# A four-stage feed-forward pipeline on one Trainium2 core: the last steps of the pipeline get instruction lists of their own, and the mixture is handed over in halves

## Chip, cores and metric

The kernel runs on one core of a Trainium2 chip. The metric is the device time of one launch in microseconds (us), taken as the median of several runs; lower is better.

## What is computed

Eight sequences (batches) of 128 tokens with 512 features pass through four layers. Layer 0 is attention over a paged cache of 512 keys and 128 new ones (32 query heads, 8 key heads), followed by a quantised linear layer. The other three layers are per-batch adapters and mixtures. Cut to what matters around the change:

```python
x = x + L0_ffn(L0_cond(x))          # attention, then an 8-bit block-scaled linear layer
x = x + L1_ffn(L1_cond(x, ids1))    # y = x @ W[id].T; scores, top 16 of 64; (y @ A.T * gate) @ B.T * 2
x = x + L2_ffn(L2_cond(x, ids2))    # linear + low-rank adapter; then:
#   base = h @ base_w.T + base_b
#   hidden = h @ A.T (64 wide); probs = softmax(h @ router.T) (16 experts), top 2, normalised
#   delta = sum over e of combine[e] * (hidden @ B[e].T);  out = base + 0.5 * delta
x = x + L3_ffn(L3_cond(x, ids3))    # low-rank adapter, then one folded 128 x 512 weight
```

## The kernel before

Every engine has its own instruction list, written out in program order in one function `program`; engines meet only through semaphores. Matrix products are made in three passes (`product`, L1551 on): an operand is split into a high part, copied by ScalarE (`hi`), and a low part, subtracted by VectorE (`lo`), and each chunk takes the passes high*high, high*low and low*high, so that a product over 512 features is 12 matmuls. Products land in PSUM (eight banks, held as the tensors S, T, O and M). A matrix that stands with tokens on partitions is turned with transposes (`turn`, L1619) before it can be multiplied.

First comes attention, 64 steps of (head group, batch), up to about 1,190 us. Behind it stands the feed-forward part, which the change touches. It works batch by batch in a software pipeline with four stages. In pipeline step s, stage a works on batch s, stage b on batch s-1, stage c on batch s-2 and stage d on batch s-3. The loop `for s in range(1, NB + 3)` stands once in the list of ScalarE, once in VectorE's and once in TensorE's, each with its own hand-written order of the pieces; step 0 and the preparation of the weights stand ahead of it. The steps 8, 9 and 10 have no stage a any more, step 9 and 10 no stage b, step 10 no stage c.

- **Stage a** (`a_quantised`, `a_lin0`, `a_x1`, `a_w1`, `a_y`, `a_wr`, `a_wa`): the first layers. Its transposes and products use the PSUM banks `turned` and `lin` (both parts of S).
- **Stage b** (`b_gated`, `b_wb`, `b_x2`, `b_la`, `b_wx`): the gated product, the sum in `res`, the low-rank adapter `hb` of layer 2 and the expert logits. `b_wx` waits for the low part of `hb` (semaphore `h_lo`) ahead of its 12 matmuls with `wx`, though only the 3 matmuls with `lbx` read it.
- **Stage c** (`c_top`, `c_spread`, `c_wc`, `c_mix`, `c_we_first`, `c_we_second`): VectorE picks two experts and spreads the weighted hidden values into `msb` (in the trace `stage`, 128 x 1024). TensorE turns them with eight transposes into the banks `mix0` and `mix1` (both parts of T), ScalarE copies both to the high part of `pt`, VectorE subtracts both low parts, and TensorE makes two products of 12 matmuls with the expert weights `we`. Only when both halves of a step are through does the next engine start.
- **Stage d** (`d_x3`, `d_l3b`, `d_lora`, `d_ag`, `d_out`): the last layer, in `mix0` and `mix1` as well. Its result leaves `mix0` by VectorE's `d_out` into `osb` (semaphore `out_sb`) and goes to memory by a DMA. Since the mixture uses the same two banks, `c_mix` of TensorE waits for `out_sb` of the batch before.

Weights are prepared once: ScalarE makes the high part (`we_hi(0)`, `we_hi(1)` for the two halves of the expert weights, 128 x 2048 each, between the copies of pipeline step 1), VectorE the low part (`we_lo(0)`, `we_lo(1)`, also in step 1; `l3b_lo` in step 2 behind `a_lin0`). VectorE's list of step 1 has in this order: `a_lin0(1)`, `a_x1(1)`, `b_gated(0)`, `q_scale(2)`, `we_lo(0)`, `b_res(0)`, `a_y(1)`, `b_x2(0)`, `q_round(2)`, `we_lo(1)`, `b_top(1)`, `b_lora(0)`, `b_gate(1)`, `c_logits(0)`. Two counters tell how many weights have their high and their low part (`high`, `low`); `part(name)` is a weight's place in the list `WEIGHTS`. GpSimd gathers the adapter weights `raw` of the next batch and makes their low part (`split_w1`), and adds biases.

## Time and profile before

| | |
|---|---|
| median of 3 runs | 1501.78 us (1501.39 to 1502.65) |
| profiled execution, its own time | 1504.56 us |
| span of the trace in it | 1502.8 us |
| TensorE matmuls busy (PE) | 1421.4 us, 95% of the span |
| VectorE busy (DVE) | 1156.4 us, 77% |
| ScalarE busy (ACT) | 953.2 us, 63% |
| GpSimd busy (POOL) | 649.6 us, 43% |
| chain that ended last | PE 73%, DVE 17%, issue 4%, ACT 3%, POOL 2% |

The span is 1.8 us shorter than the execution's own time. In the page's 40 slices PE is busy at 8 or 9 tenths almost everywhere; only the first and the last slice fall to 4 and 7, and the granted clock is 9 tenths or more in all slices but the last, where it is 7. A slice is 37.6 us long, so a hole of a few microseconds doesn't show there and has to be looked for in the timeline. In a timeline row the number in brackets is the idle time of that engine just ahead, with what released it; a matmul group's duration runs from its first start to its last end. PEld are the weight loads, which run beside the matmuls. All banks of one PSUM tensor have one name in the trace, so `turned`, `lin`, `up` and `dbank` all read S, `mix0` and `mix1` read T, `zbank` O and `up_t` M.

### The profile page before, as it was taken

To read this page: it belongs to the slowest core of one execution; us is meant where nothing else is said; L and a number is where in the kernel's file an instruction comes from. 1 tells how busy PE (TensorE), PEld (TensorE's weight loads), DVE (VectorE), ACT (ScalarE), POOL (GpSimd) and SP (SyncE) were. 2 spreads that over 40 slices of the span, in tenths; PEclk is the share of its full clock that TensorE was granted. 3 is DMA by queue.
4 is the path that set the end of the run, shared out by engine and by line. 5 is a ranking of instruction groups with operands and counts; after the bars stand their busy time and mean duration, and the time that the engine had idled before them with its cause. 6 is when DMAs were issued, how large, how long until landed. Compare 5 with 4: busy or idle time off the path is not lost.

```text
span 1502.8 us, 24249 instructions
## 1 busy us (share of the span) xinstructions
PE 1421.4 (95%) x8130; PEld 1202.7 (80%) x8130; DVE 1156.4 (77%) x2776; ACT 953.2 (63%) x2344; POOL 649.6 (43%) x725
## 2 busy tenths in 40 slices
PE   4899999999999999999999999999899898999997
PEld 4688888888888888888888888888777665788875
DVE  7878777888787778778878887788799666777742
ACT  5777777777777777777777777777666433232210
POOL 5544454645464536544654455464432132242210
PEclk9999999999999999999999999999999999999997
DMA  4310210111120102011211021011002252112000
GB/s 145 130 33 29 71 57 29 57 44 63 33 74 30 56 29 71 29 57 34 73 57 36 29 71 57 29 57 31 27 29 99 68 203 75 43 43 71 15 14 15
DMA packets 25500, 83.09 MB, mean 55 GB/s; under 512 B 7184, under 2 KB 8080, under 8 KB 21152
## 3 DMA queue, kind: packets, MB, share of 16 engines
q0 software_dynamic: 13600, 42.48, 8.9%
q1 hardware_dynamic: 11152, 38.90, 7.4%
q8 instruction: 66, 1.08, 0.3%
q14 instruction: 58, 0.48, 0.1%
q10 hardware_dynamic: 624, 0.15, 0.0%
HBM read 79.41 MB, written 2.10 MB: 54 GB/s over the span
## 4 chain that ended last, share of the span: by engine, by line
PE 73%; DVE 17%; issue 4%; ACT 3%; POOL 2%; DMA 0%; DVEq 0%; SPq 0%; POOLq 0%; ACTq 0%
PE M L1559 17%; PE O L1613 14%; PE S L1578 11%; PE M L1813 10%; PE S L1559 7%; PE T L1600 5%; DVE prob L1082 4%; DVE pT L1072 4%; PE T L1901 2%; PE T L1890 1%; PE S L1566 1%; PE T L1559 1%; POOL kv_raw L544 1%; PE T L1619 1%; PE T L1566 1%
## 5 line engine op out<-in xcount | busy, mean ns | idle before, releaser
L544 POOL DMA_INDIRECT kv_raw<-in_kv,rows x256 | 280.5, 1096 | 125.7 <-issue 63.3
L1082 DVE CUSTOM_DVE_ANT_0 prob<-S,mask,rms 128x640 f32<-128x640 f32 x256 | 225.6, 882 | 140.2 <-PE S L1578 138.4
L1578 PE MATMUL S<-kT,qT 128*128 128x320 f32 x1536 | 277.1, 316 | 6.0 <-DVE kT L1411 4.2
L1578 PEld LDWEIGHTS S<-kT,qT 128*128 128x128 f32 x1536 | 236.5, 189 | 42.6 <-issue 30.9
L697 ACT ACTIVATE pT<-T 128x512 fp32r<-128x512 f32 x320 | 188.6, 590 | 123.9 <-PE T L1600 123.3
L611 POOL TENSOR_TENSOR vc<-kv_raw,vc 128x512 fp32r<-128x512 f32 x64 | 82.4, 1287 | 390.6 <-ACT vc L869 390.6
L1613 PE MATMUL O<-pT,vc 128*128 128x512 f32 x768 | 242.1, 423 | 3.5 <-DVE pT L1072 3.0
L1072 DVE TENSOR_TENSOR pT<-T,pT 128x512 fp32r<-128x512 f32 x320 | 220.7, 690 | 28.7 <-ACT pT L697 27.2
L722 ACT ACTIVATE prob<-prob,nbias 128x640 f32<-128x640 f32 x256 | 211.8, 828 | 22.9 <-DVE nbias L1082 15.9
L1813 PE MATMUL M<-wq,xT 128*128 128x512 f32 x768 | 205.0, 414 | 17.8 <-DVE wq L1013 12.7
L1600 PE MATMUL T<-ident,prob 128*128 128x128 f32 x1280 | 192.7, 273 | 2.1 <-DVE prob L1096 2.1
L1559 PE MATMUL M<-wo,oT 128*128 128x512 f32 x768 | 186.2, 391 | 0.0
L1813 PEld LDWEIGHTS M<-wq,xT 128*128 128x128 f32 x768 | 138.0, 193 | 46.7 <-DVE xT L1007 18.0
L1559 PEld LDWEIGHTS M<-wo,oT 128*128 128x128 f32 x768 | 144.2, 188 | 32.0
L1600 PEld LDWEIGHTS T<-ident,prob 128*128 128x128 f32 x1280 | 157.7, 141 | 12.4 <-DVE prob L1096 2.6
L1613 PEld LDWEIGHTS O<-pT,vc 128*128 128x128 f32 x768 | 125.5, 190 | 17.4 <-DVE pT L1072 6.3
L728 ACT ACTIVATE prob<-prob,rsum 128x640 f32<-128x640 f32 x128 | 105.5, 824 | 43.6 <-DVE rsum L1089 43.6
L1559 PEld LDWEIGHTS M<-wkv,xT 128*128 128x128 f32 x768 | 102.6, 194 | 9.5 <-ACT qs L877 3.8
L1559 PE MATMUL M<-wkv,xT 128*128 128x256 f32 x768 | 104.4, 287 | 3.4 <-ACT qs L877 3.4
L585 POOL TENSOR_TENSOR w<-raw,w 128x512 fp32r<-128x512 f32 x32 | 42.2, 1348 | 144.2 <-ACT w L732 144.2
L935 ACT ACTIVATE kT<-T 128x512 fp32r<-128x512 f32 x64 | 38.2, 597 | 69.6 <-PE T L1890 69.6
L637 POOL TENSOR_TENSOR rms<-msq,neg_half 128x5 f32<-128x5 f32 x64 | 78.4, 1225 | 5.0
(291 smaller groups left out, 2361.0 us busy)
## 6 DMA issues: line engine op xcount, KB each, us to landing
...
```

The costliest lines, as they stand in the source:

```text
L544: pool.indirect_dma_start(kv_raw[:, n.par, t, :], None, io["kv"], bass.IndirectOffsetOnAxis(ap=rows[:, n.c, t:t + 1], axis=0))\
L611: pool.tensor_tensor(vc[:, n.par, 1, :, :], kv_raw[:, n.par, :, P:2 * P], vc[:, n.par, 0, :, :].bitcast(F32), ALU.subtract).then_inc(z.v_l ...
L697: act.activation(pT[:, tile_buffer(n, i), 0, :], T[:, i % 2, :], ACT.Copy).then_inc(z.pt_hi, 1)
L722: act.activation(prob[:, n.par, h, :], prob[:, n.par, h, :], ACT.Exp, bias=nbias[:, n.par, h:h + 1], scale=-1.0, accum_out=lsum[:, n.par, ...
L728: act.activation(prob[:, n.par, h, :], prob[:, n.par, h, :], ACT.Copy, scale=rsum[:, n.par, h:h + 1]).then_inc(z.norm_act, 1)
L1072: dve.tensor_tensor(pT[:, tile_buffer(n, i), 1, :], T[:, i % 2, :], pT[:, tile_buffer(n, i), 0, :].bitcast(F32), ALU.subtract).then_inc(z. ...
L1082: dve.tensor_tensor_reduce(prob[:, n.par, h, :].rearrange("p (a k) -> p a k", a=2), S[:, h % 2, :, 0:HALF], mask[:, n.c, :].rearrange("p ( ...
L1559: ins = pe.matmul(out, stationary(a, k), moving(b, k), start=(first and i == 0), stop=(last and i == total - 1))
L1578: ins = pe.matmul(S[:, h % 2, half, 0:HALF], qT[:, a, h * P:(h + 1) * P], kT[:, b, half * HALF:(half + 1) * HALF], start=(a == 0 and b == ...
L1600: ins = pe.transpose(T[:, i % 2, h * P:(h + 1) * P], prob[:, n.par, h, t * P:(t + 1) * P], ident[:, :])
L1613: ins = pe.matmul(O[:, :], v[:, a, :], pT[:, tile_buffer(n, i), b, :], start=(i == 0 and a == 0 and b == 0), stop=(i == NT - 1 and a == 1))
L1813: ins = pe.matmul(M[:, :], xT[:, a, k, b1 * P:(b1 + 1) * P], wq[:, b, k, :], start=(k == 0 and i == 0), stop=(k == KC - 1 and i == 2))
```

## The change

1. **Own lists for the last steps.** The loops of ScalarE, VectorE and TensorE end behind step 7, and steps 8 to 10 are written out. On TensorE `d_l3b` and `c_wc` trade places in what was step 9, `c_mix` stands ahead of `d_ag`, and in step 8 `b_la` comes behind `c_we_second`. On VectorE `c_mix` comes ahead of `d_out`, `d_res` ahead of `b_lora`, and `c_spread(7)` ahead of `d_lora(6)`. ScalarE's order of these steps stays as it was.
2. **Other banks.** The mixture of batches 6 and 7 is turned into `turned` and `lin`, which stage a needs no more, so `c_mix` of these batches doesn't wait for `out_sb`; `d_x3` of the last two batches waits for it instead.
3. **Halves.** `mix_t`, `mix_hi` and `mix_lo` count halves for all batches: each engine starts on a half when the engine before has finished that half. `c_we_second` has a wait of its own.
4. **`b_wx`** waits for `h_lo` only ahead of the 3 matmuls with `lbx`, in all steps.
5. **Expert parts.** ScalarE's `we_hi(0)` stands behind `w1_hi(1)` ahead of the loop, `we_hi(1)` behind `wb_hi`. VectorE's `we_lo` stay at their places (`we_lo(0)` is written ahead of `c_mix`, which step 1 doesn't have). `l3b_lo` goes from behind `a_lin0(2)` to behind `q_round(3)` in step 2.

In the diff below the first `c_mix` is ScalarE's, the second VectorE's; `b_wx` and what follows is TensorE's.

```diff
-WEIGHTS = ("wc0", "wr", "wa", "wc1", "wc2", "wc3", "wx", "la", "lb", "wb", "we0", "we1", "ag", "l3b")
+HIGH_ORDER = ("wc0", "wr", "wa", "wc1", "wc2", "wc3", "wx", "la", "lb", "we0", "wb", "we1", "ag", "l3b")
+LOW_ORDER = ("wc0", "wr", "wa", "wc1", "wc2", "wc3", "wx", "la", "lb", "wb", "we0", "we1", "ag", "l3b")
...
+        mix_bank = lambda b, half: ([turned, lin] if b >= NB - 2 else [mix0, mix1])[half]
...
             def c_mix(b):
-                act.wait_ge(f.mix_t, b + 1)
                 act.wait_ge(f.d_done, b)
-                act.activation(pt[:, 0, 0:KC, :], in_chunks(mix0), ACT.Copy)
-                act.activation(pt[:, 0, KC:EK, :], in_chunks(mix1), ACT.Copy).then_inc(f.mix_hi, 1)
+                for half in range(2):
+                    act.wait_ge(f.mix_t, 2 * b + half + 1)
+                    act.activation(pt[:, 0, half * KC:(half + 1) * KC, :], in_chunks(mix_bank(b, half)), ACT.Copy).then_inc(f.mix_hi, 1)
...
             w1_hi(1)
+            we_hi(0)
             a_quantised(1)
             wb_hi()
-            for s in range(1, NB + 3):
+            we_hi(1)
+            for s in range(1, NB):
...
             def c_mix(b):
-                dve.wait_ge(f.mix_hi, b + 1)
-                dve.tensor_tensor(pt[:, 1, 0:KC, :], in_chunks(mix0), pt[:, 0, 0:KC, :].bitcast(F32), ALU.subtract)
...
+                for half in range(2):
+                    dve.wait_ge(f.mix_hi, 2 * b + half + 1)
+                    lo(pt[:, 1, half * KC:(half + 1) * KC, :], in_chunks(mix_bank(b, half)), pt[:, 0, half * KC:(half + 1) * KC, :], f.mix_lo)
...
-                if s == 2:
-                    l3b_lo()
                 if 0 <= c < NB:
                     c_top(c)
...
                 if a + 1 < NB:
                     q_round(a + 1)
+                if s == 2:
+                    l3b_lo()
...
             def b_wx(b):
...
+                product(up_t[:, 0:NX], lambda a, k: xb[:, a, k, :], lambda a, k: wx[:, a, k, :], KC, last=False)
                 pe.wait_ge(f.h_lo, b + 1)
-                product(up_t[:, 0:NX], lambda a, k: xb[:, a, k, :], lambda a, k: wx[:, a, k, :], KC, last=False)
                 product(up_t[:, 0:NX], lambda a, k: hb[:, a, :], lambda a, k: lbx[:, a, :], 1, first=False).then_inc(f.lx_done, 1)
...
                 pe.wait_ge(f.mix_done, b + 1)
-                pe.wait_ge(f.out_sb, b)
-                turn(mix0, msb[:, 0:HID], KC, None)
-                turn(mix1, msb[:, HID:2 * HID], KC, f.mix_t)
+                if b == NB - 2:
+                    pe.wait_ge(f.y_lo, NB)
+                    pe.wait_ge(f.e1_bias, NB)
+                elif 0 < b < NB - 2:
+                    pe.wait_ge(f.out_sb, b)
+                for half in range(2):
+                    turn(mix_bank(b, half), msb[:, half * HID:(half + 1) * HID], KC, f.mix_t)
...
             def c_we_second(b):
+                pe.wait_ge(f.mix_lo, 2 * b + 2)
...
             def d_x3(b):
                 pe.wait_ge(f.res3, b + 1)
+                if b >= NB - 2:
+                    pe.wait_ge(f.out_sb, b)
```

The new lists of VectorE and TensorE behind step 7, in order:

```text
VectorE: d_x3(5) c_top(6) d_lora(5) c_spread(6) b_gated(7) c_mix(6) d_out(5) b_res(7) b_x2(7) d_res(6) b_lora(7)
         c_logits(7) d_x3(6) c_top(7) c_spread(7) d_lora(6) c_mix(7) d_out(6) d_res(7) d_x3(7) d_lora(7) d_out(7)
TensorE: b_gated(7) d_l3b(5) c_wc(6) c_mix(6) d_ag(5) b_wb(7) c_we_first(6) b_x2(7) c_we_second(6) b_la(7) b_wx(7)
         d_x3(6) c_wc(7) d_l3b(6) c_mix(7) d_ag(6) c_we_first(7) c_we_second(7) d_x3(7) d_l3b(7) d_ag(7)
```

Order of the instructions, first place: TensorE in step 8, behind the product with `lbc` of batch 6 (`ag` belongs to batch 5, `wb` and `la` to batch 7, `we` to batch 6). Before:

```order
L1559 MATMUL T<-ag,hd 128x512 [waits t_h3_lo]
L1559 MATMUL T<-ag,hd 128x512 x2
L1619 MATMUL T<-ident,stage 128x128 [waits t_out_sb,t_mix_done]
L1619 MATMUL T<-ident,stage 128x128 x7
L1559 MATMUL S<-wb,xb 128x512 [waits t_h_lo,t_zg_lo]
L1559 MATMUL S<-wb,xb 128x512 x11
L1559 MATMUL S<-we,pt 128x512 [waits t_mix_lo]
L1559 MATMUL S<-we,pt 128x512 x11
L1619 MATMUL M<-ident,res 128x128 [waits t_res2]
L1619 MATMUL M<-ident,res 128x128 x3
L1559 MATMUL S<-xb,la 128x128 [waits t_x2_lo]
L1559 MATMUL S<-xb,la 128x128 x11
```

Changed:

```order
L1598 MATMUL S<-lbc,hb 128x512 x3
L1658 MATMUL S<-ident,stage 128x128 [waits t_e1_bias,t_y_lo,t_mix_done]
L1658 MATMUL S<-ident,stage 128x128 x7
L1598 MATMUL T<-ag,hd 128x512 [waits t_h3_lo]
L1598 MATMUL T<-ag,hd 128x512 x2
L1598 MATMUL S<-wb,xb 128x512 [waits t_h_lo,t_zg_lo]
L1598 MATMUL S<-wb,xb 128x512 x11
L1598 MATMUL S<-we,pt 128x512 [waits t_mix_lo]
L1598 MATMUL S<-we,pt 128x512 x11
L1658 MATMUL M<-ident,res 128x128 [waits t_res2]
L1658 MATMUL M<-ident,res 128x128 x3
L1598 MATMUL S<-we,pt 128x512 [waits t_mix_lo]
```

The turning of `stage` (the mixture of batch 6) now stands ahead of `ag`, goes to S and waits for `y_lo` and `e1_bias`, not for `out_sb`; the second product with `we` stands where the one with `la` stood and has a wait.

Second place: TensorE from the product with `wx` of batch 7 on. Before:

```order
L1559 MATMUL M<-wx,xb 128x80 [waits t_h_lo]
L1559 MATMUL M<-wx,xb 128x80 x11
L1559 MATMUL M<-lbx,hb 128x80 x3
L1619 MATMUL T<-ident,res 128x128 [waits t_res3]
L1619 MATMUL T<-ident,res 128x128 x3
L1559 MATMUL T<-xd,l3b 128x128 [waits t_x3_lo]
L1559 MATMUL T<-xd,l3b 128x128 x11
L1559 MATMUL S<-wc,xb 128x512 [waits t_res3]
L1559 MATMUL S<-wc,xb 128x512 x11
L1559 MATMUL S<-lbc,hb 128x512 x3
L1559 MATMUL T<-ag,hd 128x512 [waits t_h3_lo]
L1559 MATMUL T<-ag,hd 128x512 x2
```

Changed:

```order
L1598 MATMUL M<-wx,xb 128x80 x12
L1598 MATMUL M<-lbx,hb 128x80 [waits t_h_lo]
L1598 MATMUL M<-lbx,hb 128x80 x2
L1658 MATMUL T<-ident,res 128x128 [waits t_out_sb,t_res3]
L1658 MATMUL T<-ident,res 128x128 x3
L1598 MATMUL S<-wc,xb 128x512 [waits t_res3]
L1598 MATMUL S<-wc,xb 128x512 x11
L1598 MATMUL S<-lbc,hb 128x512 x3
L1598 MATMUL T<-xd,l3b 128x128 [waits t_x3_lo]
L1598 MATMUL T<-xd,l3b 128x128 x11
L1658 MATMUL S<-ident,stage 128x128 [waits t_mix_done]
L1658 MATMUL S<-ident,stage 128x128 x7
```

The wait for `h_lo` now stands behind the 12 matmuls with `wx`; the product with `l3b` stands behind the ones with `wc` and `lbc`, and the turning of the last mixture ahead of `ag`.

Third place: ScalarE from the copy of the adapter weights of batch 1 on (`we` are the expert weights, `aq` the quantised batch, `xa` the first sum). Before:

```order
L799 ACTIVATE aq<-S 128x512 [waits t_lin0,t_aq_t]
L732 ACTIVATE wb<-wb_raw 128x2048 [waits t_pe_fold,t_wb_in]
L732 ACTIVATE xa<-S 128x512 [waits t_z_done,t_x1_t]
L732 ACTIVATE xb<-M 128x512 [waits t_wc_done,t_zg_t]
L776 ACTIVATE four<-T 40x512 [waits t_pe_four]
L778 ACTIVATE enc_a<-T 40x128 [waits t_pe_four]
L809 ACTIVATE stage<-S 128x512 [waits t_y_t,t_y_done]
L732 ACTIVATE w_102<-raw 128x2048 [waits t_y_done,t_w1_in]
L732 ACTIVATE we<-we_raw 128x2048 [waits t_we_in]
L732 ACTIVATE xa<-S 128x512 [waits t_y_t]
```

Changed:

```order
L739 ACTIVATE we<-we_raw 128x2048 [waits t_we_in]
L806 ACTIVATE aq<-S 128x512 [waits t_lin0,t_aq_t]
L739 ACTIVATE wb<-wb_raw 128x2048 [waits t_pe_fold,t_wb_in]
L739 ACTIVATE we<-we_raw 128x2048 [waits t_we_in]
L739 ACTIVATE xa<-S 128x512 [waits t_z_done,t_x1_t]
L739 ACTIVATE xb<-M 128x512 [waits t_wc_done,t_zg_t]
L783 ACTIVATE four<-T 40x512 [waits t_pe_four]
L785 ACTIVATE enc_a<-T 40x128 [waits t_pe_four]
L816 ACTIVATE stage<-S 128x512 [waits t_y_t,t_y_done]
L739 ACTIVATE w_102<-raw 128x2048 [waits t_y_done,t_w1_in]
```

Both copies of `we_raw` moved up, one ahead of `aq` and one ahead of `xa`; the queue behind the second adapter copy is free of them.

## Rows read from the trace of the kernel before

**Rows 1.** Stretches: length, busy us of PE, PEld, DVE, ACT, POOL; granted clock; DMA share, GB/s.

```profile
1260.00:1280.00 20.00, 12.84 (x63) 10.04 (x62) 14.12 (x42) 3.69 (x9) 0.00 (x0) 0.83 0.15 53
...
1466.00:1467.00 1.00, 1.00 (x4) 0.81 (x3) 0.00 (x0) 0.00 (x0) 0.00 (x0) 0.50 0.00 0
```

**Rows 2.** Waits of PE, 1284 to 1446 us: total, times, longest.

```profile
PE T L1619 <- DVE res L1377: 1.8, 5, 0.5
```

**Rows 3.** Timeline, ACT, three copies: start, duration, idle time before and releaser.

```profile
1236.62 0.60 ACT L799 ACTIVATE aq<-S 128x512 bf16<-128x512 bf16 x1 [4.05 <-PE S L1630]
...
1243.41 0.60 ACT L732 ACTIVATE xa<-S 128x512 fp32r<-128x512 f32 x1 [4.40 <-PE S L1619]
...
1250.14 1.91 ACT L732 ACTIVATE we<-we_raw 128x2048 fp32r<-128x2048 f32 x1
```

**Rows 4.** Timeline, DVE and POOL in pipeline steps 0 and 1.

```profile
1220.62 0.42 DVE L1137 TENSOR_SCALAR qb<-qa 128x512 int32<-128x512 int32 x1
...
1252.15 2.84 DVE L1104 TENSOR_TENSOR we<-we_raw,we 128x2048 fp32r<-128x2048 f32 x1 [4.51 <-ACT we L732]
...
1257.32 1.28 POOL L599 TENSOR_TENSOR res<-res,bias 128x512 f32<-128x512 f32 x1
...
1257.58 1.31 DVE L1137 TENSOR_SCALAR qb<-qa 128x512 int32<-128x512 int32 x1
...
1261.91 2.28 DVE L1104 TENSOR_TENSOR we<-we_raw,we 128x2048 fp32r<-128x2048 f32 x1
...
1266.21 0.35 DVE L1329 SCALAR_TENSOR_TENSOR hb<-S,sel,hb 128x128 fp32r<-128x128 f32 x1
```

**Rows 5.** Timeline, PE and DVE, end of step 1 and start of step 2.

```profile
1262.05 0.40 PE L1630 MATMUL S<-identb,dq 128*128 128x128 bf16 x4 [0.18 <-DVE dq L1142]
...
1266.71 2.76 PE L1559 MATMUL M<-wx,xb 128*128 128x80 f32 x12 [4.27 <-DVE hb L1329]
...
1273.35 0.66 PE L1619 MATMUL S<-ident,res 128*128 128x128 f32 x4 [0.66 <-DVE res L1272]
...
1275.20 0.69 DVE L1104 TENSOR_TENSOR l3b<-l3b_raw,l3b 128x512 fp32r<-128x512 f32 x1 [1.91 <-ACT l3b L732]
...
1278.77 0.69 DVE L1104 TENSOR_TENSOR xa<-S,xa 128x512 fp32r<-128x512 f32 x1
...
1279.51 4.61 PE L1559 MATMUL S<-w,xa 128*128 128x512 f32 x12 [2.06 <-DVE xa L1104]
```

**Rows 6.** Timeline, PE and DVE at full clock, pipeline step 7.

```profile
1441.02 2.99 PE L1559 MATMUL S<-we,pt 128*128 128x512 f32 x12
...
1443.86 1.43 PE L1559 MATMUL M<-wx,xb 128*128 128x80 f32 x12
```

**Rows 7.** Timeline, PE and DVE, steps 8 and 9.

```profile
1450.60 1.22 DVE L1364 TENSOR_TENSOR stage<-sm 128x1024 f32<-128x1024 f32 x1
...
1453.30 0.69 DVE L1104 TENSOR_TENSOR xb<-M,xb 128x512 fp32r<-128x512 f32 x1 [1.48 <-ACT xb L732]
...
1454.73 1.06 PE L1619 MATMUL T<-ident,stage 128*128 128x128 f32 x8 [1.48 <-DVE osb L1393]
...
1463.16 1.59 PE L1559 MATMUL S<-xb,la 128*128 128x128 f32 x12 [1.41 <-DVE xb L1104]
...
1464.55 4.55 PE L1559 MATMUL S<-we,pt 128*128 128x512 f32 x12
...
1472.60 1.55 PE L1559 MATMUL T<-xd,l3b 128*128 128x128 f32 x12 [1.41 <-DVE xd L1104]
...
1473.99 4.56 PE L1559 MATMUL S<-wc,xb 128*128 128x512 f32 x12
...
1475.68 1.21 DVE L1364 TENSOR_TENSOR stage<-sm 128x1024 f32<-128x1024 f32 x1
...
1480.86 1.06 PE L1619 MATMUL T<-ident,stage 128*128 128x128 f32 x8 [0.94 <-DVE osb L1393]
...
1484.42 7.37 PE L1559 MATMUL S<-we,pt 128*128 128x512 f32 x24 [2.50 <-DVE pt L1371]
```

More of the change, by code:

```diff
@@ L1549, in _ @@
                     c_logits(b)
+            d_x3(NB - 3)
+            c_top(NB - 2)
+            d_lora(NB - 3)
+            c_spread(NB - 2)
+            b_gated(NB - 1)
+            c_mix(NB - 2)
+            d_out(NB - 3)
+            b_res(NB - 1)
+            b_x2(NB - 1)
+            d_res(NB - 2)
+            b_lora(NB - 1)
+            c_logits(NB - 1)
+            d_x3(NB - 2)
+            c_top(NB - 1)
+            c_spread(NB - 1)
+            d_lora(NB - 2)
+            c_mix(NB - 1)
+            d_out(NB - 2)
+            d_res(NB - 1)
+            d_x3(NB - 1)
+            d_lora(NB - 1)
+            d_out(NB - 1)
         @block.tensor
@@ L1727, in d_l3b @@
                 if b == 0:
-                    pe.wait_ge(f.low, part("l3b"))
+                    pe.wait_ge(f.low, low_part("l3b"))
                 pe.wait_ge(f.x3_lo, b + 1)
```

100 lines of the change are left out of this document (64 added, 36 removed).

## Prediction

> **What bounds the kernel now.** I read the busy shares by stretch first, then the waits of TensorE (PE), then the timeline of PE, VectorE (DVE) and ScalarE (ACT) behind attention, 1200 us to the end. In the loop's middle, 1284 to 1446 us, PE is full: the only wait worth naming is for DVE's `d_res`, 5 times, 1.8 us in all [rows 2]. So work taken from other engines in steps 2 to 7 gives nothing, and gains lie where PE stands still: at the first handing over of the pipeline, 1262 to 1280 us, where PE is busy 12.84 of 20 us at a granted clock of 0.83 [rows 1], and in steps 8 to 10. Each hole costs twice. Beside the idle time, a slow stretch follows it: 12 matmuls of 512 columns take 2.99 us at the full clock [rows 6], but 4.55, 4.56 and 4.61 us behind such holes [rows 7, 5], where the granted clock is 0.50, the 1.2 GHz level instead of 2.4 [rows 1]. One slow stretch costs some 1.6 us.
>
> **The last steps, piece by piece.** In steps 8 and 9 PE idles 1.48 us (the mixture of batch 6, for `osb`), 1.41 (`la`, for the low part of `xb`), 1.41 (`l3b`, for `xd`), 0.94 (the last mixture, for `osb`) and 2.50 us (`we`, for `pt`): 7.74 us [rows 7]. Slow stretches add 4.55 - 2.99 = 1.56, 4.56 - 2.99 = 1.57 and 7.37 - 2 x 2.99 = 1.39, in sum 4.52 [rows 7, 6]. Together 12.26 us. What the change does to each:
>
> - *Other banks.* `msb` of batch 6 is ready at 1450.60 + 1.22 = 1451.8, while PE works on `wc` and `lbc`; the turning no longer waits for `osb` but follows at once. The 1.48 us go. Next is `wb`, which needs the low part of `xb`, there at 1453.30 + 0.69 = 1454.0. PE, with eight transposes (1.06) and the three matmuls with `ag` (a quarter of 2.99) behind `lbc`, which ends at 1454.73 - 1.48 - 0.75 = 1452.5, comes there at 1454.3: no wait.
> - *Order in step 8.* `la` stands behind `we`'s second half, so 2.99 us of products cover ACT's and DVE's parts of `x2`: 1.41 us go. `we` has its first half of `pt` long before. `wx` now runs ahead of `h_lo`, its 1.43 us cover the two small operations on `hb`.
> - *Order in step 9.* `wc` and `lbc` (some 3.7 us) run while ACT and DVE make `xd`: 1.41 us go. Late next is the last mixture. In the trace `c_spread` ends at 1475.68 + 1.21 = 1476.89, that is 5.7 us behind the end of PE's work ahead of `l3b` (1472.60 - 1.41 = 1471.19); without `d_lora` ahead of it (0.35, the duration of its like in [rows 4]) 5.35 us. PE has 3.7 + 1.55 = 5.3 us of products for it. I leave 0.5 us of idle time here.
> - *Halves.* From the start of the last turning to the first `we` it is 1484.42 - 1480.86 = 3.56 us now, two halves one after the other on each engine. One half of turning is 0.53; the operations of ACT and DVE of that size are 0.60 and 0.69 [rows 3, 5]. Without the second half of each, about 0.53 + 0.5 + 0.6 (they overlap by some tenths), 1.95 us are left, of which 1.06 + 0.75 are the turning itself and `ag`. 0.2 us of idle time stay, 2.3 of 2.50 go.
> - The rest of the chain, from `d_res(7)` to the last DMA, stays as it is.
>
> With another 0.5 us for small hand-overs, 1.2 of 7.74 us are left. Of the slow stretches I keep one (1.5 us): from `la` to the last `we` PE has mostly narrow products, and such thin work with a hole is what stood before the slow stretches here too. Bounds: none stays (11.1 us gained) or all do (6.6). Value taken: 12.3 - 1.2 - 1.5 = **9.6 us**.
>
> **The expert parts and step 1 to 2.** ACT's two copies of the expert weights move into times in which ACT idles 4.05 and 4.40 us [rows 3]; a copy takes 1.91 us, and `aq`, `wb` and `xa` behind them come no later. If that cover were gone, the first sum would slip by at most 1.9 us for each. DVE's 4.51 us of waiting for the first copy go [rows 4], but DVE then waits for PE's turning of `x2`, so this alone gives some 0.2 us. What it moves is GpSimd's work: with `we_lo(0)` done before GpSimd's split begins, that split ends sooner, and so does the bias addition behind it. That one, 1257.32 for 1.28 us, ran beside `q_round`'s first operation, which took 1.31 us against 0.42 when undisturbed [rows 4]. It should now be done by then: 0.9 us. The Trainium skill (SBUF - State Buffer, Who interferes with whom) has the two share one port pair that either blocks for a whole instruction; the pair of rows agrees.
>
> So `hb`'s low part is ready at 1266.56 - 1.1 = 1265.5. Before, `wx` ran only then, 2.76 us at the low clock, behind 4.27 us of idle time [rows 5]; now it runs inside the hole. What it gives to the path is between 1.43 (its full-clock time) and 2.76; I take 2.4, near the upper end, since DVE's gating and logits have to be done as well and then decide. The first sum of batch 2 turns 1.1 + 2.4 = 3.5 us earlier, at 1269.85 instead of 1273.35. `l3b_lo` leaves the place ahead of `c_top` with its 1.91 of waiting and 0.69 of work, 2.6 us, so the low part of `xa` ends at 1279.46 - 6.1 = 1273.4 [rows 5]. PE then decides: 1269.85 + 0.66 + 2.99 + 0.75 = 1274.25 instead of 1279.51: 5.3 us. The product with `w1` itself takes 3.0 instead of 4.61: 1.6 more. Holes of 1.7 us ahead of `lbx` and 1.3 us ahead of the turning remain, so I keep one slow stretch, 1.5 us. Last, `l3b_lo`'s 0.69 us now stand ahead of `b_top` in step 2, on DVE, for which PE waits already [rows 2]: 0.5 us back. Sum 5.3 + 1.6 - 1.5 - 0.5 = **4.9 us**; 6.4 without the slow stretch, 3.4 with a second one.
>
> **Edits at no cost.** The halves in steps 2 to 7 move copies that lie under PE's products; one wait more on `c_we_second`, met long before. `wx` ahead of `h_lo` changes nothing there, as `hb` is ready. No DMA moves. Bound: 0.1 us for a wait, 6 steps, 0.6 us.
>
> **Sum.** 9.6 + 4.9 = 14.5 us. Against the profiled execution's 1504.56 us that is 1490.1; that execution lies 2.8 us above the median of the runs, 1501.78, from which I expect **1487.3 us**.
>
> **The clock rule.** The rows show falls after holes of 1.41 us already. The Trainium skill (TensorE: Matmul & The Clock Gate, HAM oscillation) puts the fall down to idle gaps between groups of matmuls; with nearly all gaps gone it would keep the clock up, which is the first rival.
>
> **Rivals.**
> - *The clock stays up.* Both kept slow stretches vanish: 14.5 + 3.0 = 17.5 us, 1484.3. For it: the loop's middle has narrow products as well and PE waits there only up to 0.5 us [rows 2]. Against: holes of 1.3 and 1.7 us remain in step 1. Chance 0.15.
> - *The clock falls as often as before.* Only idle time is won: 6.6 + 3.4 = 10.0 us, 1491.8. Chance 0.13.
> - *The first hand-over gives nothing*, as `we_lo(1)` (2.28 us, [rows 4]) still stands on DVE ahead of `b_top` and `hb`, and all engines meet there again: 9.6 us, 1492.2. Against it: `wx` no longer waits for it. Chance 0.12.
> - *Slower.* The new wait points thin out PE's stream in each of steps 2 to 7, and the clock falls there too. A stretch costs 1.6 us [rows 7, 6]; from 10 stretches on the gain is gone; two per step, 12 of them, give 14.5 - 19.2 = -4.7, 1506.5. Against: the order of products there is the same and no wait is late. Chance 0.02.
> - *Nothing changes*, if the steady loop gives back what the ends win; no row speaks for it. 1501.8, chance 0.02.
>
> The forecast keeps 0.56. The range from 1483.5 to 1492.0 takes in the first two rivals and the forecast with the bounds of its clock terms, 0.84 in sum. A measurement can tell about 0.2%, 3 us, from no change: faster 0.96, same 0.02, slower 0.02.
>
> **What would show it.** In the changed profile: no idle time ahead of the mixture of batch 6 and of `la`; under 1 us ahead of the last mixture; `we`'s 24 matmuls starting some 9 us earlier; `wx` of batch 0 directly behind the turning of `dq`, and `lbx` alone waiting; no l3b row between `a_lin0` and `c_top` in step 2; loop steps of the same length as before. I am wrong if ACT is late for `aq` at 1236 us, if a wait for `mix_lo` ahead of a second half shows, if steps 2 to 7 grow, or if the granted clock falls elsewhere.

## The result and the profile after

| | before | changed |
|---|---|---|
| median of 4 runs, us | 1502.22 (1501.39 to 1502.76) | 1489.26 (1483.5 to 1490.31) |
| profiled execution, its own time, us | 1504.56 | 1490.31 |
| span of its trace, us | 1502.8 | 1488.5 |

The changed kernel is faster: the ratio of the times is 0.9905 with a 95% interval from 0.9887 to 0.9923. Its PE is busy 1414.8 us, 95% of the span as before, with 6.6 us less of busy time; that alone says nothing about where the time went. The trace has to be cut into parts whose ends mean the same in both kernels. I use the start of PE's first product with `wr` (behind attention) and the starts of the products with `lbc` of batches 0, 1 and 6:

| part, us | before | changed | gained |
|---|---|---|---|
| start to `wr` of batch 0 (attention, code unchanged) | 1227.74 | 1229.71 | -1.97 |
| `wr` of batch 0 to `lbc` of batch 0 | 48.88 | 46.92 | 1.96 |
| to `lbc` of batch 1 | 32.32 | 30.10 | 2.22 |
| to `lbc` of batch 6 (five steady steps) | 142.79 | 142.40 | 0.39 |
| to the end | 51.07 | 39.37 | 11.70 |

So 16.3 us are gained behind attention, and 2.0 of them are missing from the profiled span, because this execution came out of attention later; the last section shows that the granted clock differs there, with the same code. The table is the base of everything below, and the sum of its last four rows is the part that the change can be made answerable for.

**The end.** PE's timeline from the mixture of batch 6 on, in steps 8 to 10 of the changed kernel (S<-ident,stage is the turning of the mixture, now in the banks `turned` and `lin`):

```profile
1449.82 1.03 PE L1658 MATMUL S<-ident,stage 128*128 128x128 f32 x8
...
1457.40 3.00 PE L1598 MATMUL S<-we,pt 128*128 128x512 f32 x12
1460.23 1.45 PE L1598 MATMUL S<-xb,la 128*128 128x128 f32 x12
...
1463.58 2.98 PE L1598 MATMUL S<-wc,xb 128*128 128x512 f32 x12
...
1467.08 1.45 PE L1598 MATMUL T<-xd,l3b 128*128 128x128 f32 x12
1469.34 1.09 PE L1658 MATMUL S<-ident,stage 128*128 128x128 f32 x8 [0.81 <-DVE stage L1381]
...
1471.47 5.74 PE L1598 MATMUL S<-we,pt 128*128 128x512 f32 x24 [0.34 <-DVE pt L1121]
1478.06 0.66 PE L1658 MATMUL T<-ident,res 128*128 128x128 f32 x4 [0.85 <-DVE res L1393]
1480.13 2.66 PE L1598 MATMUL T<-xd,l3b 128*128 128x128 f32 x12 [1.41 <-DVE xd L1121]
1483.64 1.65 PE L1598 MATMUL T<-ag,hd 128*128 128x512 f32 x3 [0.84 <-DVE hd L1401]
```

No row has a bracket where [rows 7] show 1.48, 1.41 and 1.41 us; of the 0.94 ahead of the last mixture 0.81 are left, now for another reason (`stage` is late, not `osb`), and of 2.50 ahead of the last `we` 0.34. That is 1.15 us of idle time in place of 7.74. And the three stretches at the low clock are gone: `we` 3.00, `wc` 2.98 and the last 24 with `we` 5.74 us, where [rows 7] have 4.55, 4.56 and 7.37. Only behind the last three holes, which stood in the kernel before too, does the clock still fall: `l3b` takes 2.66 us, against 1.45 at 1467.08.

**The first hand-over.** Timelines of ScalarE, VectorE and GpSimd in steps 0 and 1 of the changed kernel:

```profile
1234.44 1.89 ACT L739 ACTIVATE we<-we_raw 128x2048 fp32r<-128x2048 f32 x1
1238.59 0.60 ACT L806 ACTIVATE aq<-S 128x512 bf16<-128x512 bf16 x1 [2.26 <-PE S L1669]
...
1240.88 1.90 ACT L739 ACTIVATE we<-we_raw 128x2048 fp32r<-128x2048 f32 x1
1245.38 0.60 ACT L739 ACTIVATE xa<-S 128x512 fp32r<-128x512 f32 x1 [2.60 <-PE S L1658]
...
1252.30 4.94 POOL L592 TENSOR_TENSOR w<-raw,w 128x512 fp32r<-128x512 f32 x4 [11.42 <-ACT w L739]
1258.17 1.27 POOL L606 TENSOR_TENSOR res<-res,bias 128x512 f32<-128x512 f32 x1 [0.93 <-PE M L1658]
...
1259.29 0.43 DVE L1154 TENSOR_SCALAR qb<-qa 128x512 int32<-128x512 int32 x1
...
1267.05 0.35 DVE L1346 SCALAR_TENSOR_TENSOR hb<-S,sel,hb 128x128 fp32r<-128x128 f32 x1
```

ScalarE still waits, 2.26 and 2.60 us, ahead of `aq` and `xa` (4.05 and 4.40 in [rows 3]): the two copies lie in idle time. GpSimd's split of the adapter weights, four additions, takes 4.94 us where it took 7.03 in the kernel before, and its bias addition behind it comes earlier. `q_round`'s first operation starts when that addition is all but over (1259.29 against 1259.44) and takes 0.43 us, not 1.31 [rows 4]. Against the first `wr`, `hb` comes at 37.34 us; before it was at 38.47.

PE's timeline, end of step 1 and start of step 2, and below it two rows of the stretches (length, busy us of PE, PEld, DVE, ACT, POOL; granted clock; DMA share, GB/s):

```profile
1263.42 1.51 PE L1598 MATMUL M<-wx,xb 128*128 128x80 f32 x12
1267.46 0.53 PE L1598 MATMUL M<-lbx,hb 128*128 128x80 f32 x3 [2.52 <-DVE hb L1346]
...
1269.69 1.09 PE L1658 MATMUL M<-ident,stage 128*128 128x128 f32 x4 [0.80 <-DVE tiny L1354]
1271.52 1.11 PE L1658 MATMUL S<-ident,res 128*128 128x128 f32 x4 [0.74 <-DVE res L1289]
1272.29 4.51 PE L1598 MATMUL S<-wc,xb 128*128 128x512 f32 x12
...
1277.33 2.89 PE L1598 MATMUL S<-w,xa 128*128 128x512 f32 x12
...
1298.79 0.66 PE L1658 MATMUL T<-ident,res 128*128 128x128 f32 x4 [1.19 <-DVE res L1393]
```

```profile
1268.00:1269.00 1.00, 0.84 (x3) 0.20 (x2) 0.94 (x3) 0.00 (x0) 0.00 (x0) 0.85 0.00 0
...
1275.00:1276.00 1.00, 1.00 (x5) 0.81 (x4) 1.00 (x2) 0.00 (x0) 0.00 (x0) 0.73 0.00 0
```

`wx` stands directly behind the turning of `dq`, `lbx` alone waits. The 2.06 us ahead of the product with `w` are gone and it takes 2.89 us instead of 4.61 [rows 5]. But there is a slow stretch all the same. The granted clock falls in the microsecond from 1268, right behind the 2.52 us hole, reads 0.50 from 1269 on, and comes back in the one from 1275; both turnings (1.09 and 1.11 us) and `wc` (4.51) lie in it. In step 2 PE waits 1.19 us for `d_res`, where it was 0.5 [rows 2], with a short slow stretch behind it (1299 to 1302). From `wr` of batch 0 to `lbc` of batch 1 the low-clock time is 10.3 us, in the kernel before 10.2; PE is idle for 7.18 us there, before 9.58, and busy for 69.84, before 71.62. So 2.4 of the 4.2 us gained are idle time, and the rest is that less of an equally long low clock lies over products.

The steady steps (waits of PE, 1284 to 1440 us, total, times, longest):

```profile
PE T L1658 <- DVE res L1393: 3.0, 5, 1.2
```

That is more than the 1.8 us of [rows 2], though the steps aren't longer.

### The profile page after: what moved, and what is told of

Same layout as the page of the kernel before. It is cut to its first block, busy times and chain, and to the rows that moved or that the text cites. A ratio compares the mean times of both kernels' runs of the same rounds, so it can differ in the third digit from the quotient of the medians.

```text
span 1488.5 us, 24241 instructions
## 1 busy us (share of the span) xinstructions
PE 1414.8 (95%) x8122; PEld 1200.3 (81%) x8130; DVE 1155.2 (78%) x2776; ACT 952.9 (64%) x2344; POOL 647.5 (43%) x725
## 4 chain that ended last, share of the span: by engine, by line
PE 74%; DVE 17%; issue 4%; ACT 3%; POOL 2%; DMA 0%; DVEq 0%; SPq 0%; POOLq 0%; ACTq 0%
PE M L1598 17%; PE O L1652 15%; PE S L1617 11%; PE M L1859 10%; PE S L1598 7%; PE T L1639 5%; DVE prob L1099 4%; DVE pT L1089 4%; PE T L1947 2%; PE T L1936 1%; PE T L1598 1%; PE S L1605 1%; POOL kv_raw L551 1%; PE T L1605 1%; PE T L1658 1%
## 5 line engine op out<-in xcount | busy, mean ns | idle before, releaser
L618 POOL TENSOR_TENSOR vc<-kv_raw,vc 128x512 fp32r<-128x512 f32 x64 | 82.2, 1284 | 390.0 <-ACT vc L876 390.0
```

The source lines that it names most:

```text
L618: pool.tensor_tensor(vc[:, n.par, 1, :, :], kv_raw[:, n.par, :, P:2 * P], vc[:, n.par, 0, :, :].bitcast(F32), ALU.subtract).then_inc(z.v_l ...
```

## Experiments

Twelve kernels ran. "Low-clock time" is (1 - granted clock) x 2 summed over the profile's rows of 1 us, since the low level is half of the high one; behind attention it was 27.2 us before and 17.9 us in the changed kernel. The ratios below are taken against runs of the kernel before that were made beside the experiment, with medians of 1503.45, 1503.48 and 1503.04 us; wx_only, l3b_only and we_only have one run each. Parts, in us, of each profiled execution:

| kernel | `wr` 0 to `lbc` 0 | to `lbc` 1 | to `lbc` 6 | to the end | low-clock |
|---|---|---|---|---|---|
| before | 48.88 | 32.32 | 142.79 | 51.07 | 27.2 |
| changed | 46.92 | 30.10 | 142.40 | 39.37 | 17.9 |
| tail_only | 48.86 | 30.64 | 142.29 | 39.32 | 11.0 |
| early_only | 45.08 | 29.00 | 142.84 | 51.34 | 21.8 |
| old_order | 45.16 | 28.88 | 142.47 | 43.91 | 13.7 |
| old_banks | 45.08 | 28.88 | 142.39 | 45.22 | 18.2 |
| whole | 46.97 | 30.22 | 143.07 | 39.89 | 16.3 |
| early_lo | 46.38 | 28.48 | 145.51 | 38.03 | 21.2 |
| fill_early | 45.02 | 28.86 | 142.35 | 38.29 | 4.4 |
| fill_end | 45.60 | 28.45 | 142.43 | 37.56 | 4.0 |
| both | 45.59 | 28.46 | 142.50 | 37.57 | 4.7 |
| wx_only | 48.64 | 28.77 | 142.77 | 51.35 | 28.1 |
| l3b_only | 48.84 | 28.98 | 142.81 | 47.99 | 18.3 |
| we_only | 49.42 | 29.39 | 142.84 | 49.66 | 24.7 |

### The two halves of the change apart

`tail_only` is the changed kernel with `b_wx`, `l3b_lo` and ScalarE's `we_hi` back in their old places; `early_only` is the kernel before with these three edits and nothing of the rest.

```diff
-                product(up_t[:, 0:NX], lambda a, k: xb[:, a, k, :], lambda a, k: wx[:, a, k, :], KC, last=False)
                 pe.wait_ge(f.h_lo, b + 1)
+                product(up_t[:, 0:NX], lambda a, k: xb[:, a, k, :], lambda a, k: wx[:, a, k, :], KC, last=False)
...
-            we_hi(0)
             a_quantised(1)
             wb_hi()
-            we_hi(1)
...
+                if s == 2:
+                    l3b_lo()
                 if 0 <= c < NB:
                     c_top(c)
```

> The changed kernel with the three early edits taken back (wx behind the wait for h_lo, l3b_lo ahead of c_top in step 2, we_hi in step 1). My theory (both ends pay by themselves): the hole of 4.3 us ahead of wx and the one of 2.1 us ahead of the product with w1 in step 2 are back, the end from lbc of batch 6 to the last write is as short as in the changed kernel (36.2 us instead of 47.9 to the start of the last osb), gain against the kernel before about 11 to 12 us, some 1490.5. Rival (the end only pays when it starts in another phase of the clock, or the first hand-over pays nothing): the end takes 3 us longer than in the changed kernel, or this kernel is as fast as the changed one, 1489.

Measured: 1491.37 us, 0.9914 of before (0.9898 to 0.9929). The end takes 39.32 us, as in the changed kernel. At the first hand-over the old holes are back:

```profile
1267.55 2.75 PE L1600 MATMUL M<-wx,xb 128*128 128x80 f32 x12 [4.27 <-DVE hb L1348]
...
1280.34 3.02 PE L1600 MATMUL S<-w,xa 128*128 128x512 f32 x12 [2.06 <-DVE xa L1123]
```

The product with `w` behind the same 2.06 us of idle time takes 3.02 us here and 4.61 in the kernel before, with the same code up to there. A hole is thus not sure to bring a slow stretch.

> The kernel before with only the three early edits. My theory: 4 to 6 us less than before, some 1497, with the end as long as before (47.9 us). Rival (the first hand-over pays nothing, what it wins is given back in step 2 by the later l3b_lo and a slow stretch): within 1.5 us of before.

Measured: 1496.01 us, 0.9953 (0.9935 to 0.9971). From `wr` of batch 0 to `lbc` of batch 1 it takes 74.08 us against 81.20 before, and its end is the old one, 51.34. So the two halves of the change don't touch each other: the end's 11.7 us need none of the early edits, and these work without it (its median is 7.4 us below that of the kernel before, 1503.45, where 4 to 6 were expected).

How much the early edits are worth depends on how the clock happens to fall. Five executions have the new code up to `lbc` of batch 1: 77.02 us (changed) and 77.19 (whole), but 74.08 (early_only), 74.04 (old_order) and 73.96 (old_banks). Two have the old: 81.20 (before) and 79.50 (tail_only). The difference lies between 2.3 and 7.2 us, 5.1 between the means. The clock rows say what sets the two groups of the new code apart. In early_only the clock falls behind the same 2.5 us hole, at 1264, but is back at 1267, ahead of `wc`, and it doesn't fall in step 2, in spite of a wait of 1.32 us there:

```profile
1267.00:1268.00 1.00, 0.26 (x3) 0.22 (x3) 0.94 (x3) 0.00 (x0) 0.00 (x0) 0.81 0.00 0
```

So the hole brought a fall in all five. In early_only, old_order and old_banks the clock was back ahead of `wc`; in the changed kernel and whole it stayed low over `wc`, and these two alone have the short slow stretch in step 2.

### The end, edit by edit

`old_order` keeps the new banks and the halves but has the pieces of steps 8 to 10 in their old order, on TensorE (shown) and on VectorE:

```diff
-            c_we_first(NB - 2)
             b_x2(NB - 1)
-            c_we_second(NB - 2)
             b_la(NB - 1)
+            c_we_second(NB - 2)
...
             d_x3(NB - 2)
+            d_l3b(NB - 2)
             c_wc(NB - 1)
-            d_l3b(NB - 2)
+            d_ag(NB - 2)
             c_mix(NB - 1)
-            d_ag(NB - 2)
```

> The changed kernel with steps 8 to 10 in the order of before, but with the new banks and the halves. My theory (the holes ahead of la and l3b are made by the order, 1.4 us each, and draw the slow stretches of 1.56 and 1.57 us behind them; only the 1.5 and 0.9 us of waiting for osb are the banks' share): the end is 4 to 7 us longer than in the changed kernel, some 1494. Rival (the banks do it, the order is for show): under 1.5 us longer.

Measured: 1489.91 us, 0.9916 (0.9896 to 0.9935), and 43.91 us at the end, 4.5 more than the changed kernel. The holes ahead of `la` and `l3b` come back to the hundredth, and idle time grows by 1.41 + 1.41 + 1.03 - 0.81 - 0.34 = 2.70 us. With the second hole a slow stretch comes back; behind the first, `we` takes 2.99 us, where [rows 7] have 4.55 behind the same hole (rows of PE's timeline):

```profile
1453.81 1.56 PE L1598 MATMUL S<-xb,la 128*128 128x128 f32 x12 [1.41 <-DVE xb L1121]
...
1461.70 1.60 PE L1598 MATMUL T<-xd,l3b 128*128 128x128 f32 x12 [1.41 <-DVE xd L1121]
1463.09 4.55 PE L1598 MATMUL S<-wc,xb 128*128 128x512 f32 x12
...
1470.95 5.78 PE L1598 MATMUL S<-we,pt 128*128 128x512 f32 x24 [1.03 <-DVE pt L1121]
```

`old_banks` has the mixture of batches 6 and 7 in `mix0` and `mix1` again, with the wait for `out_sb`, and therefore behind `d_ag` and `d_out`:

```diff
-        mix_bank = lambda b, half: ([turned, lin] if b >= NB - 2 else [mix0, mix1])[half]
+        mix_bank = lambda b, half: [mix0, mix1][half]
...
             c_wc(NB - 2)
-            c_mix(NB - 2)
             d_ag(NB - 3)
+            c_mix(NB - 2)
```

> The changed kernel with the mixture of the last two batches in mix0 and mix1 again, waiting for osb, so that c_mix has to stand behind d_ag on TensorE and behind d_out on VectorE; the rest of the new order and the halves stay. Banks' theory (the 1.48 us ahead of the mixture of batch 6 and most of the 0.94 us ahead of the last one are the bank's): from lbc of batch 6 to the end of the span 2 to 4 us longer than the 39.4 us of the changed kernel. Rival (with the new order osb is ready in time): under 1 us longer.

Measured: 1489.62 us, 0.9915 (0.989 to 0.9939), and 45.22 us at the end, 5.85 more than the changed kernel and more than the 2 to 4 expected:

```profile
1445.18 1.06 PE L1658 MATMUL T<-ident,stage 128*128 128x128 f32 x8 [1.48 <-DVE osb L1409]
...
1464.13 0.97 PE L1598 MATMUL T<-ag,hd 128*128 128x512 f32 x3 [1.04 <-DVE hd L1401]
1466.04 1.94 PE L1658 MATMUL T<-ident,stage 128*128 128x128 f32 x8 [0.94 <-DVE osb L1409]
1468.60 7.39 PE L1598 MATMUL S<-we,pt 128*128 128x512 f32 x24 [0.62 <-DVE pt L1121]
```

Idle time grows by 1.48 + 1.04 + 0.94 + 0.62 - 0.81 - 0.34 = 2.93 us; the last mixture (1.94 us, not 1.06) and the first part of the 24 products with `we` (7.39, not 5.74) run at the low clock, which is 2.5 us more. By idle time the banks are worth as much as the order; the rest of either is the clock of one execution. All the same, both kernels' times are hardly above the changed kernel's. In the profiled executions that is because the hand-over was 3 us shorter (74.04 and 73.96 against 77.02) and attention ended 2.3 and 3.9 us earlier. By the times alone either edit would have looked worthless; the cut by parts shows them.

`whole` hands the mixture over whole, as before, on all three engines:

```diff
-                    act.wait_ge(f.mix_t, 2 * b + half + 1)
+                act.wait_ge(f.mix_t, 2 * b + 2)
...
-                    dve.wait_ge(f.mix_hi, 2 * b + half + 1)
+                dve.wait_ge(f.mix_hi, 2 * b + 2)
...
-                pe.wait_ge(f.mix_lo, 2 * b + 1)
+                pe.wait_ge(f.mix_lo, 2 * b + 2)
```

> The changed kernel with the mixture handed over whole: ScalarE waits for all eight transposes, VectorE for both copies, TensorE for both low parts; everything else stays. Halves' theory: only the last mixture is uncovered, so the wait ahead of the last we grows from 0.34 to about 1.9 us, the end is 1.6 us longer (and perhaps a slow stretch of 1.5 us comes back), and steps 2 to 7 stay as they are. Rival (ag and the turning cover it): no change.

Measured: 1489.9 us, 0.99 (0.9879 to 0.9921). The wait ahead of the last `we` is 1.5 us longer:

```profile
1473.98 5.74 PE L1598 MATMUL S<-we,pt 128*128 128x512 f32 x24 [1.86 <-DVE pt L1121]
```

but the end grows by 0.52 us only, as the clock stayed up one product longer (`l3b` 1.63 against 2.66). The five steady steps take 143.07 us, 0.67 more than in the changed kernel. The six kernels that hand over whole have 142.77 to 143.07, those in halves 142.29 to 142.50 (early_lo apart, see below): the halves give about 0.1 us for each steady step.

### The first hand-over, edit by edit

Each of the three early edits alone, on the kernel before (one profiled execution each).

> The kernel before with the wait for hb's low part moved behind the 12 matmuls with wx, and nothing else. From the start of the first product with wr of batch 0 to the product with lbc of batch 1 the kernel before takes 81.2 us and the one with all three early edits 74.1. My theory: wx runs inside the hole, so the product with lbx and what stands behind it come 1.4 to 2.4 us earlier, but l3b_lo still holds VectorE ahead of the low part of xa, so at most some 2 us of it reach the product with lbc of batch 1: 79 to 80 us. Rival (PE's own order sets this part): all 2.4 us and a slow stretch less, 77 us or less.

> The kernel before with l3b_lo behind q_round in step 2, and nothing else. My theory: it takes 2.6 us off VectorE's chain to the low part of xa, but the turning of the first sum still starts late, so the product with w1 starts at most 1.4 us earlier: 79.8 to 81 us from the first wr of batch 0 to the lbc of batch 1, against 81.2. Rival: VectorE's list alone decides, 78.6 us or less.

> The kernel before with ScalarE's two copies of the expert weights moved up, and nothing else. My theory: the bias addition on GpSimd ends before q_round's first operation, which then takes 0.43 us and not 1.31, and hb's low part comes 1.1 us earlier; 80 us from the first wr of batch 0 to the lbc of batch 1. It also lets the l3b copy of ScalarE come earlier, so VectorE's 1.91 us wait for it shrinks: down to 78.5 if that counts. Rival (the copies lie beside other work anyway): 81.2 and q_round's operation still 1.31 us.

Measured, `wr` of batch 0 to `lbc` of batch 1: 77.41, 77.82 and 78.81 us, against 81.20 before, 79.50 for the same code in tail_only, and 74.08 for all three. wx_only and l3b_only came out near or in the range of their rivals, we_only between its two figures. In l3b_only VectorE's list did decide alone: the 2.06 us are gone although the first sum is turned where it was before (0.66 us of waiting ahead of it, 4.27 ahead of `wx`). In wx_only the hole ahead of `lbx` is 2.85 us, and what hid the late `xa` was the slow clock itself:

```profile
1272.79 5.08 PE L1559 MATMUL S<-wc,xb 128*128 128x512 f32 x12
...
1278.64 3.03 PE L1559 MATMUL S<-w,xa 128*128 128x512 f32 x12
```

VectorE had the low part of `xa` at 1278.58, just when `w` started; with `wc` at 3.0 us PE would have waited 2 us. In we_only `qb` takes 0.43 us, `hb` comes 1.1 us earlier against `wr` (37.37), and the 1.91 us wait for `l3b`'s copy did not shrink (2.35), as ScalarE makes it behind `xa` in any case. One execution each doesn't rank the three, since a slow stretch more or less is as large as their differences. The wait ahead of `w` goes by l3b_only alone; in the other two a slow `wc` stands ahead of it, and in we_only (`wc` 4.46 us) 0.71 us of it are left. The gains are 2.1, 1.7 and 0.7 us against the 79.50, and 5.4 together. Only all three bring `lbc` of batch 0 forward, 45.08 instead of 48.6 to 49.4.

`early_lo` moves VectorE's `we_lo(1)` and `l3b_lo`, in the changed kernel, into its idle time ahead of `b_x2`:

```diff
                 if a < NB:
                     a_y(a)
+                if s == 1:
+                    we_lo(1)
+                if s == 2:
+                    l3b_lo()
                 if 0 <= b < NB:
                     b_x2(b)
```

> The changed kernel with we_lo(1) and l3b_lo moved on VectorE to behind a_y, ahead of b_x2, where VectorE idles 4.4 us in step 1 and about 2.5 us in step 2. My theory (what is left of the hole ahead of lbx, 2.52 us, is we_lo(1)'s 2.29 us ahead of b_top; the wait of 1.19 us in step 2 and the slow stretch behind it come from l3b_lo's 0.69 us): another 3 to 6 us less than the changed kernel, 1483 to 1486, the hole ahead of lbx under 0.5 us. Rival (the hole is set by something else, such as the scores or ScalarE): no difference beyond 1 us.

Measured: 1484.19 us (5 runs), 0.9874 (0.9854 to 0.9894). PE's timeline at the hand-over and in step 7:

```profile
1263.09 0.40 PE L1669 MATMUL S<-identb,dq 128*128 128x128 bf16 x4 [0.63 <-DVE dq L1159]
...
1265.45 0.86 PE L1598 MATMUL M<-lbx,hb 128*128 128x80 f32 x3 [0.42 <-DVE hb L1346]
...
1270.33 5.02 PE L1598 MATMUL S<-wc,xb 128*128 128x512 f32 x12
...
1440.70 0.63 PE L1658 MATMUL M<-ident,stage 128*128 128x128 f32 x4 [0.34 <-DVE tiny L1354]
1441.77 2.73 PE L1598 MATMUL T<-xd,l3b 128*128 128x128 f32 x12 [0.45 <-DVE xd L1121]
1444.30 5.03 PE L1598 MATMUL S<-wc,xb 128*128 128x512 f32 x12
```

The 2.52 us hole shrank to 0.42. VectorE pays part of it back: `we_lo(1)` meets GpSimd's split there (2.74 us instead of 2.29), the split takes 7.01 us as in the kernel before, and `qb` takes 1.55 us again. And the clock fell all the same: at 1264, behind a hole of 0.63 us and ahead of those of 0.42 and 0.66, and it stayed low until 1274, over `wc` of batch 0; and at 1441, in step 7, behind holes of 0.34 and 0.45 us that stand in the kernel before at full clock. That one costs the steady steps 3.1 us (145.51). The five runs lie between 1483.3 and 1489.52, and the interval overlaps that of the changed kernel. `lbc` 0 to `lbc` 1 fell to 28.48 us, and the wait for `d_res` in step 2 from 1.19 to 0.77.

### Matmuls whose result nobody reads

Are the slow stretches a cost of their own, apart from the holes? `fill_early` puts eight matmuls between `wx` and `lbx` of batch 0, into `mix1`, which nobody reads then; `fill_end` is early_lo with 3, 5 and 3 of them ahead of `d_x3`, `d_l3b` and `d_ag` of the last batch; `both` is fill_end with three more between `wx` and `lbx`.

```diff
+            def fill(bank, count):
+                for _ in range(count):
+                    pe.matmul(bank, w0[:, 0, 0:P], w0[:, 0, :], start=True, stop=True)
...
+                if b == 0:
+                    fill(mix1, 8)
                 pe.wait_ge(f.h_lo, b + 1)
...
             c_we_second(NB - 1)
+            fill(up, 3)
             d_x3(NB - 1)
+            fill(up, 5)
             d_l3b(NB - 1)
+            fill(up, 3)
             d_ag(NB - 1)
```

> The changed kernel with 8 bf16 matmuls of 512 columns, whose result nobody reads, between wx and lbx of batch 0 on TensorE, in the hole of 2.52 us. Clock's theory (the slow stretches follow a hole in thin work, and cost by themselves): the wait ahead of lbx falls under 1 us with nothing else delayed, the product with wc behind it takes 3.0 instead of 4.5 us and the way from wr of batch 0 to lbc of batch 0 is 1 to 1.7 us shorter than 46.9. Rival (the stretches come from elsewhere, or at random): wc still takes 4.5 us, and the filling costs up to 0.5 us.

Measured: 1484.18 us, 0.9868 (0.9852 to 0.9885).

```profile
1263.27 1.67 PE L1706 MATMUL T<-w 128*128 128x512 bf16 x7
1265.71 0.53 PE L1598 MATMUL M<-lbx,hb 128*128 128x80 f32 x3 [0.77 <-DVE hb L1346]
...
1270.18 2.97 PE L1598 MATMUL S<-wc,xb 128*128 128x512 f32 x12
```

`lbx` starts no earlier than `hb` allows, but `wc` takes 2.97 us instead of 4.51, and there is no slow stretch ahead of the last hole: 4.4 us of low-clock time behind attention, all from 1477 us on. The 73.88 us from `wr` 0 to `lbc` 1 are less than the changed kernel's 77.02, but no better than the 74.0 of the three other executions of its code. So the fill doesn't beat a good execution of the same code; it may be that it makes good ones more frequent: its four runs lie between 1482.81 and 1484.42, the changed kernel's between 1483.5 and 1490.31.

> The kernel early_lo with 3, 5 and 3 such matmuls in the three last holes of TensorE (0.85, 1.41 and 0.84 us, ahead of the last d_x3, d_l3b and d_ag), in a bank that nobody reads any more. Clock's theory: the last l3b takes 1.5 instead of 2.3 to 2.7 us and the last ag 0.84 instead of 1.65, 1.5 to 2 us less than early_lo from lbc of batch 6 to the end. Rival (the fillings stand in the way of the chain, each by a few tenths, or the clock falls all the same): no gain, or up to 1 us of loss.

Measured: 1483.61 us, 0.9865 (0.9848 to 0.9882).

```profile
1473.35 1.24 PE L1706 MATMUL S<-w 128*128 128x512 bf16 x5
1474.93 1.55 PE L1598 MATMUL T<-xd,l3b 128*128 128x128 f32 x12 [0.33 <-DVE xd L1121]
...
1477.33 0.98 PE L1598 MATMUL T<-ag,hd 128*128 128x512 f32 x3 [0.18 <-DVE hd L1401]
```

`l3b` and `ag` of the last batch take 1.55 and 0.98 us (2.66 and 1.65 in the changed kernel), and the end takes 37.56 us. For `l3b` that isn't the fills' doing: it took 1.56 us in early_lo and in tail_only, and 1.55 in fill_early, which have no fill at the end (rows of fill_early):

```profile
1475.21 1.55 PE L1598 MATMUL T<-xd,l3b 128*128 128x128 f32 x12 [1.41 <-DVE xd L1121]
1477.61 1.65 PE L1598 MATMUL T<-ag,hd 128*128 128x512 f32 x3 [0.84 <-DVE hd L1401]
```

`ag` is another matter, 1.43 us in early_lo and 1.65 in fill_early. Against early_lo's end of 38.03 us the fills gain 0.47 us, where 1.5 to 2 were expected.

> The changed kernel with VectorE's expert part and l3b_lo ahead of b_x2 (early_lo), three matmuls into an unused bank ahead of the product with lbx of batch 0, and the 3, 5 and 3 matmuls in the last three holes (fill_end). My theory, that the fills keep the clock and cost nothing: 73.5 us from the first wr of batch 0 to the lbc of batch 1, 37.6 from the lbc of batch 6 to the end, low-clock time behind attention 4 us or less; 1483 us, as fill_end or 0.5 us less. Rival: the fills delay what stands behind them by their own length, 1484.5.

Measured: 1483.01 us (4 runs), 0.9871 (0.9855 to 0.9888); 74.05 us from `wr` 0 to `lbc` 1 and 37.57 at the end. The end held as expected, the hand-over did not: `wc` of batch 0 took 4.59 us, with holes of 0.59, 0.82 and 1.20 us ahead of it, where fill_early with 0.77, 0.82 and 1.20 had none of it. The fills cost nothing that shows, and the early ones aren't a sure cure. early_lo and the three kernels with fills can't be told apart from each other. All three with fills are faster than the kernel before. The intervals of fill_early and fill_end end just below the 0.9887 at which the changed kernel's begins, that of `both` ends at 0.9888; so they are most likely faster than the changed kernel too, by some 5 us. How much of that is the fills' own isn't shown, as early_lo without any comes to 1484.19.

## Why the prediction came out as it did

Forecast 1487.3 us in a range from 1483.5 to 1492.0, measured 1489.26; for the profiled execution 1490.1, measured 1490.31. The direction and the places were right. That the profiled time was met to 0.2 us is partly luck: the change gained 16.3 us behind attention where the sum said 14.5, and 2.0 us were lost in attention, which no step of mine spoke of.

- **Idle time at the end.** Forecast 7.74 to 1.2 us, measured 1.15. Each piece is where it was put: none ahead of the mixture of batch 6, of `wb` and of `la`; 0.81 (forecast 0.5) ahead of the last mixture, 0.34 (forecast 0.2) ahead of `we`. That the sum was met to 0.05 us is luck: these two are 0.45 us over their forecast, and the 0.5 us kept for small hand-overs did not come. old_order, old_banks and whole each bring back their own waits.
- **The slow stretch kept at the end (1.5 us) did not come.** None came between `la` and the last `we`. With it the term is 9.6 + 1.5 = 11.1, the bound; measured 11.7. No run takes the other 0.6 us apart. An estimate: where no hole stands between them, one group of matmuls starts before the one ahead has ended (`we` at 1457.40, the turning ahead of it 1457.04 + 0.60 = 1457.64), by 0.15 to 0.24 us, and there are three such holes fewer.
- **The first hand-over, up to the product with `w`**: forecast 5.3 - 1.5 us earlier, measured 51.77 - 47.62 = 4.15 against the first `wr`; the product itself 1.6 shorter, measured 1.72. The 0.9 us of `qb`, and 1.1 for `hb`, measured 0.88 and 1.13. The hole ahead of `lbx` was put at 1.7 us and is 2.52, that ahead of the turning of the first sum at 1.3 and is 0.74, with another 0.80 ahead of the turning of `stage`. PE itself came to the hole 0.81 us earlier (the turning of `dq` starts 33.50 us behind `wr`, before it was 34.31), which the forecast had left out. What counts came as said: `lbx` starts 3.77 us earlier and the first sum is turned 3.80 us earlier, forecast 3.5.
- **Step 2 cost more than forecast**: 0.5 us for `l3b_lo`, 5.87 - 4.18 = 1.7 measured. That isn't the price of `l3b_lo`. PE's wait for `d_res` in step 2 grew from 0.51 to 1.19 us; 0.4 of it go when early_lo takes `l3b_lo` away from there (0.77), and in wx_only the moved `wx` alone makes the wait 0.68. In l3b_only the wait is 0.51 still, with 0.6 us of waiting for `hb` in its place. So 0.5 us was about right, and the missing term is the second slow stretch, which the sum had only in its bound: early_only, without it, takes 28.32 us from `w` to `lbc` of batch 1, the changed kernel 29.40. Net 4.2 us for 4.9, inside the bounds of 3.4 and 6.4; over the seven executions above it was 2.3 to 7.2, wider than these bounds.
- **Edits at no cost.** wx_only shows what `wx` ahead of `h_lo` does in the steady steps: the waits for `d_res` grow from 0.33 to some 0.5 us, but the steps stay (142.77 and 142.79). The wait only moved. The halves, put at nothing, give 0.1 us a step.
- **The rivals.** "The clock stays up" is half true: not at the hand-over of this execution, but at the end, and one of the four runs, 1483.5, is where that rival put it (1484.3). "The clock falls as often as before" holds for the hand-over, with 10.2 and 10.3 us of low clock, and not for the end. "The hand-over gives nothing" falls with early_only. Slower through slow stretches in steps 2 to 7 did not come in this kernel; early_lo's step 7 shows that the mechanism exists, at one place and not at ten.

The premise that a slow stretch follows each hole was wrong in the kernel before already, where nothing is slow behind the hole of 1.48 us ahead of the turning:

```profile
1455.55 3.00 PE L1559 MATMUL S<-wb,xb 128*128 128x512 f32 x12
```

What stays open is why the clock falls where it does, and for how long. Against the rule "one hole of over a microsecond, one slow stretch" speak the 2.06 us hole of tail_only without one, the hole of 1.41 us ahead of `la`, with one in the kernel before and none in old_order, and early_lo, with two behind holes under 0.7 us. For a share of the holes in it speaks fill_early, in one execution: with the 2.5 us hole filled the clock didn't fall at the hand-over, while in the thirteen other executions it did. The Trainium skill (TensorE: Matmul & The Clock Gate, HAM oscillation) ties it to idle gaps between groups of matmuls; all cases here lie near such gaps, but the gap's length didn't decide.
